# Cross attention, gated recurrence and the routing's norm and softmax as one block in one planned order, with filler products on TensorE

### What is the reference?

```python
x = x + cross_attention(layernorm(x), ctx, ctx)     # softmax((x Wq + bq)(ctx Wk + bk)^T / 32) ctx
x = x + rmsnorm(three_layers(layernorm(x)))         # below
x = x + expert_choice_ffn(layernorm(x))             # 8 experts, top 16 of 64 rows of each sequence
x = x + sixteen_head_attention(layernorm(x), ctx)
x = x + state_space_block(layernorm(x))
x = x + top2_of_8_experts(x)

def layer(x):                                       # one of the three, 128 channels, 64 steps
    x_conv = cb + sum(shifted(x, k) * cw[:, k] for k in range(4))
    r_t, i_t = sigmoid(x_conv @ wr.T + rb), sigmoid(x_conv @ wi.T + ib)
    a_t = sigmoid(log_a) ** (8.0 * r_t)
    b_t = sqrt(clip(1.0 - a_t * a_t, 1e-6)) * (i_t * x_conv)
    h = scan(a_t, b_t)                              # h_t = a_t h_(t-1) + b_t, with floors on log a
    return rmsnorm(h @ wo.T, norm_w)

affinity = softmax(layernorm(x) @ gate_w.T)         # the routing of expert_choice_ffn
```

### What was edited?

Cross attention, the recurrence and the routing's norm and softmax become one block, `stage_front`. One task list covers all three, with durations, arrivals of the loads as tasks of an engine "IO", and a table of priorities per task found by a search; `plan` (moved, with "IO" added) turns it into one order that all engines follow. Ahead of most PE tasks stand filler products (bf16, 128x128 by 128x512, into a bank that nobody reads), as many as fill 0.8 of the gap that the plan foresees, at 0.22 us each. The input gate's product goes from GpSimd to VectorE, and so does the sum of variance and epsilon in the three norms. The second piece of the weight pack is loaded from SyncE's queue behind the context instead of ScalarE's. Router and softmax run half by half. GpSimd's set-up work of the blocks now stands ahead of the first norm. The one border that is left stands behind the softmax.

```diff
--- before.py
+++ after.py
+DRAIN = {"PE": 0.18, "ACT": 0.07, "DVE": 0.07, "POOL": 0.1, "IO": 0.0}
+DUMMY = 0.22
...
+        gaps[name] = starts[name] - max([free[engine]] + [seen[other] for other in frees])
...
+def front_order():
+
+    tasks = {}
+
+    def add(what, l, u, engine, length, *needs, frees=()):
+        tasks[(what, l, u)] = (engine, length, [n for n in needs if n is not None], [n for n in frees if n is not None])
+
+    def norm(st, u, *needs):
+        add(st + "stats", 0, u, "DVE", 1.0, *needs)
+        add(st + "rstd", 0, u, "POOL", 0.72, (st + "stats", 0, u))
+        add(st + "norm", 0, u, "DVE", 0.57, (st + "rstd", 0, u))
...
+    arrive = lambda what, length, after, u=0: add(what, 0, u, "IO", length, after)
+    arrive("x_in", 4.6, None, 0)
+    arrive("x_in", 2.3, ("x_in", 0, 0), 1)
+    arrive("ctxT_in", 0.4, ("x_in", 0, 1), 0)
+    arrive("ctxT_in", 1.6, ("ctxT_in", 0, 0), 1)
+    arrive("ctx_in", 2.7, ("ctxT_in", 0, 1))
+    arrive("w_in", 2.7, ("ctx_in", 0, 0))
+    arrive("rest_in", 6.0, ("w_in", 0, 0))
+    w_in = ("w_in", 0, 0)
...
+        add("a_x", 0, u, "PE", 0.25, ("a_norm", 0, u))
+        add("a_xT", 0, u, "ACT", 0.4, ("a_x", 0, u))
+        add("a_k", 0, u, "PE", 0.87, ("ctxT_in", 0, u))
+        add("a_kT", 0, u, "ACT", 0.63, ("a_k", 0, u))
+        add("a_q", 0, u, "PE", 0.45, ("a_xT", 0, u))
+        add("a_qT", 0, u, "ACT", 0.43, ("a_q", 0, u), ("bq", 0, 0))
+        add("a_s", 0, u, "PE", 0.7, ("a_qT", 0, u), ("a_kT", 0, u))
+        add("a_top", 0, u, "DVE", 0.42, ("a_s", 0, u))
+        add("a_prob", 0, u, "ACT", 0.62, ("a_top", 0, u))
+        add("a_probT", 0, u, "PE", 0.25, ("a_prob", 0, u))
+        add("a_probT_copy", 0, u, "DVE", 0.5, ("a_probT", 0, u))
+        add("a_o", 0, u, "PE", 0.7, ("a_probT_copy", 0, u), ("ctx_in", 0, 0))
+        add("a_add", 0, u, "DVE", 0.62, ("a_o", 0, u))
+    add("rates_e", 0, 0, "ACT", 0.4, w_in)
+    add("rates", 0, 0, "DVE", 0.2, ("rates_e", 0, 0))
...
+            add("xc", l, u, "DVE", 1.85, x)
+            for g in range(2):
+                add(f"gate{g}", l, u, "PE", 0.45, ("xc", l, u))
+            for g in range(2):
+                add(f"inv{g}", l, u, "ACT", 0.37, (f"gate{g}", l, u), ("neg_bias", 0, 0) if g == 0 else ("small", 0, 0))
+                add(f"lninv{g}", l, u, "ACT", 0.32, (f"inv{g}", l, u))
+                add(f"sig{g}", l, u, "ACT", 0.32, (f"lninv{g}", l, u))
+            add("ix", l, u, "DVE", 0.42, ("sig1", l, u))
+            add("a2", l, u, "ACT", 0.38, ("sig0", l, u), ("rates", 0, 0))
+            add("left", l, u, "DVE", 0.22, ("a2", l, u))
+            add("ln", l, u, "ACT", 0.32, ("left", l, u))
+            add("root", l, u, "ACT", 0.32, ("ln", l, u))
+            add("loga", l, u, "DVE", 0.33, ("sig0", l, u), ("rates", 0, 0))
+            add("sum", l, u, "DVE", 0.64, ("loga", l, u))
+            add("step", l, u, "DVE", 0.42, ("sum", l, u))
+            add("decay", l, u, "ACT", 0.33, ("step", l, u))
+            add("drive", l, u, "DVE", 0.42, ("root", l, u), ("ix", l, u))
+            add("scan", l, u, "DVE", 0.64, ("drive", l, u), ("decay", l, u))
+            add("y", l, u, "PE", 0.45, ("scan", l, u))
+            add("square", l, u, "ACT", 0.34, ("y", l, u))
+            add("mean", l, u, "PE", 0.45, ("square", l, u))
+            add("logvar", l, u, "ACT", 0.37, ("mean", l, u))
+            add("rs", l, u, "ACT", 0.32, ("logvar", l, u))
+            add("norm", l, u, "DVE", 0.48, ("rs", l, u))
+        add("zT", 0, u, "PE", 0.25, ("norm", LAYERS - 1, u))
+        add("add", 0, u, "DVE", 0.45, ("zT", 0, u))
...
+    add("fold_w", 0, 0, "PE", 0.5, ("rest_in", 0, 0), ("neg_bias", 0, 0))
+    add("fold_copy", 0, 0, "ACT", 0.5, ("fold_w", 0, 0))
+    add("delta", 0, 0, "ACT", 0.8, ("rest_in", 0, 0))
+    for k in range(HALVES):
+        add("ones", 0, k, "POOL", 0.95, ("inT", 0, 0), ("ones", 0, k - 1) if k else None)
+    return tasks
...
+FRONT_PRIORITY = {
+    "a20_0": 19.4, "a21_0": -9.0, "a21_1": -33.4, "a22_1": 4.3, "a_k0_0": 11.1, "a_k0_1": 9.7, "a_kT0_1": -1.8,
+    "a_norm0_0": 9.5, "a_norm0_1": 1.1, "a_o0_0": -1.9, "a_o0_1": -11.5, "a_prob0_0": 9.6, "a_prob0_1": 2.3,
...
+def front_plan():
+
+    return plan(front_order(), lambda name: FRONT_PRIORITY.get(front_key(name), 0.0))
...
+    FILL = 0.8
...
+            sp.dma_start(chip.w[:, W_CUT[1]:W_CUT[2]], a["pack"][:, W_CUT[1]:W_CUT[2]]).then_inc(chip.w_in[1], 16)
...
+            def fill(task):
+
+                for _ in range(int(FILL * GAPS[task] / DUMMY)):
+                    nc.tensor.matmul(bank_f[:], warm[:, 0:P], warm[:], start=True, stop=True)
...
+                nc.tensor.matmul(bank_w[:, 0:P], chip.ones[:], chip.ones[:], start=True, stop=True)
+            pe.wait_ge(warmed, 1)
+            for task in ORDER:
+                what, l, u = task
...
+                if what not in ("a_x", "a_k") and task in GAPS:
+                    fill(task)
+                if what in ("a_x", "in", "c_x"):
+                    st, done = {"a_x": ("a_", ax_ps), "in": ("b_", in_ps), "c_x": ("c_", cx_ps)}[what]
+                    pe.wait_ge(xn_ready[st][u], 1)
+                    transposed(bank_x[u][:, 0:HALF], rows, u, done[u])
...
+                elif what == "router":
+                    pe.wait_ge(cx_sb[u], 1)
...
+                        last = nc.tensor.matmul(bank_x[u][:, HALF + t * E0:HALF + (t + 1) * E0], tiles_in(xT_c, u)[:, t, :],
+                                                chip.weight("router0"), start=True, stop=True)
+                    last.then_inc(logits_ps[u], 1)
...
-            act.wait_ge(chip.w_in[2], 16)
-            nc.scalar.activation(chip.delta[:], chip.weight("log_delta"), ACT.Exp).then_inc(delta_step, 1)
-            act.wait_ge(delta_step, 1)
...
+                elif what == "delta":
+                    act.wait_ge(chip.w_in[2], 16)
+                    nc.scalar.activation(chip.delta[:], chip.weight("log_delta"), ACT.Exp).then_inc(delta_step, 1)
...
-                if what == "ix":
-                    pool.wait_ge(sig_ready[1][u], l + 1)
-                    nc.gpsimd.tensor_tensor(g[:, cols[u]], sig[:, 1, cols[u]], xc[:, cols[u]], ALU.mult).then_inc(ix_ready[u], 1)
+                if what[2:] == "rstd":
+                    st, w = what[:2], slice(TPH * u, TPH * u + TPH)
+                    pool.wait_ge(mv_ready[st][u], 1)
+                    nc.gpsimd.tensor_tensor(chip.rstd[:, w], chip.ve[:, w], chip.neghalf[:, w], ALU.pow).then_inc(rstd_ready[st][u], 1)
...
+                elif what == "ix":
+                    dve.wait_ge(xc_ready[u], l + 1)
+                    dve.wait_ge(sig_ready[1][u], l + 1)
+                    nc.vector.tensor_tensor(g[:, c], sig[:, 1, c], xc[:, c], ALU.mult).then_inc(ix_ready[u], 1)
...
+                elif what == "shifted":
+                    dve.wait_ge(logits_ps[u], 1)
+                    logits = bank_x[u][:, HALF:HALF + TPH * E0].rearrange("p (t e) -> p t e", e=E0)
+                    steps.done(nc.vector.tensor_reduce(c_top[:, w], logits, AX_X, ALU.max))
+                    nc.vector.tensor_tensor(shifted[:, w, :], logits, c_top[:, w].unsqueeze(2).broadcast_to([P, TPH, E0]),
+                                            ALU.subtract).then_inc(shifted_ready[u], 1)
+                elif what == "shares":
+                    dve.wait_ge(raised_ready[u], 1)
+                    steps.done(nc.vector.tensor_reduce(c_total[:, w], raised[:, w, :], AX_X, ALU.add))
+                    steps.done(nc.vector.reciprocal(c_share[:, w], c_total[:, w]))
+                    nc.vector.tensor_tensor(chip.aff[:, 0:TILES * E0].rearrange("p (t e) -> p t e", e=E0)[:, w, :], raised[:, w, :],
+                                            c_share[:, w].unsqueeze(2).broadcast_to([P, TPH, E0]), ALU.mult)
 
 def stage_experts0(chip):
...
-            for u in range(HALVES):
-                pe.wait_ge(xn_ready, u + 1)
-                for t in tiles_of(u):
-                    last = nc.tensor.transpose(bank_x[0][:, t * P:(t + 1) * P], chip.xn[:, t, :], chip.ident[:])
-                last.then_inc(xT_ps, 1)
-            pe.wait_ge(xT_sb, 1)
-            for t in range(TILES):
-                last = nc.tensor.matmul(bank_x[1][:, t * E0:(t + 1) * E0], xT[:, t * P:(t + 1) * P],
-                                        chip.weight("router0"), start=True, stop=True)
-            last.then_inc(logits, 1)
-            pe.wait_ge(aff_ready, 1)
...
-            norm_both(chip, dve, steps, mv_ready, rstd_ready, xn_ready)
...
-            dve.wait_ge(logits, 1)
-            steps.done(nc.vector.tensor_reduce(top[:], scores, AX_X, ALU.max))
-            nc.vector.tensor_tensor(shifted[:], scores, along(top[:]), ALU.subtract).then_inc(shifted_ready, 1)
-            dve.wait_ge(raised_ready, 1)
-            steps.done(nc.vector.tensor_reduce(total[:], raised[:], AX_X, ALU.add))
-            steps.done(nc.vector.reciprocal(share[:], total[:]))
```

(258 more changed lines are left out.)

409 lines of the change are left out of this document (93 added, 316 removed), and 28 rows, old and new, of the table FRONT_PRIORITY.

### What does the profiler show before the change?

How to read it: one execution, slowest core, us unless ns; L and a number is a source line. 1 busy time by engine, 2 the same in 40 slices (tenths; PEclk the granted TensorE clock), 3 DMA queues, 4 the chain that set the end, 5 groups by cost and what they waited for, 6 DMA issues and landing times. The chain is left out here.

```text
span 234.5 us, 3903 instructions; the slowest of 8 cores (231.9 to 234.5 us)
## 1 busy us (share of the span) xinstructions
PE 181.5 (77%) x1377; PEld 139.4 (59%) x1377; DVE 136.9 (58%) x407; ACT 119.7 (51%) x313; POOL 40.5 (17%) x87
## 2 busy tenths in 40 slices
PE   6372437758542639989879999899599999999993
PEld 6141223325220529979733454567479999999993
DVE  1426657778735351795364765875898535844322
ACT  2350195776840413223326877883278734866550
POOL 1504021110204029950030000211411001000000
PEclk9978575555755555999999999999999999999999
DMA  6999999900000000000000000000000000000000
GB/s 132 230 333 319 345 341 334 325 12 0 0 0 1 0 0 0 4 0 3 0 0 0 4 0 3 3 1 3 0 0 3 0 0 4 1 25 0 0 3 22
DMA packets 2921, 14.37 MB, mean 61 GB/s; under 512 B 324, under 2 KB 1622, under 8 KB 2134
## 3 DMA queue, kind: packets, MB, share of 16 engines
q1 hardware_dynamic: 2342, 13.26, 17.4%
q10 hardware_dynamic: 560, 0.87, 1.7%
HBM read 13.86 MB, written 0.26 MB: 60 GB/s over the span
## 5 line engine op out<-in xcount | busy, mean ns | idle before, releaser
L1620 ACT ACTIVATE d_h<-d_bk,c_w 128x256 f32<-128x256 f32 x64 | 25.1, 476 | 17.7 <-PE d_bk L1516 17.7
L1532 PE MATMUL d_bk<-c_w,d_h 128*128 128x128 f32 x256 | 31.1, 275 | 0.0
L1532 PEld LDWEIGHTS d_bk<-c_w,d_h 128*128 128x128 f32 x256 | 29.9, 192 | 0.1
L1514 PE MATMUL d_bk<-d_fT_hi,c_w_hi 128*128 128x256 f32 x64 | 19.5, 305 | 0.0
L1777 DVE SCALAR_TENSOR_TENSOR c_x<-d_bk,d_comb,c_x 128x128 f32<-128x128 f32 x32 | 9.8, 346 | 15.6 <-PE d_bk L1532 15.6
L1554 ACT ACTIVATE d_prob<-d_bk,d_negtop 128x128 f32<-128x128 f32 x64 | 17.8, 386 | 2.0 <-PE d_bk L1395 1.6
L1515 PE MATMUL d_bk<-d_fT_lo,c_w_hi 128*128 128x256 f32 x64 | 17.9, 279 | 0.0
L1516 PE MATMUL d_bk<-d_fT_hi,c_w_lo 128*128 128x256 f32 x64 | 17.9, 279 | 0.0
L1685 DVE TENSOR_REDUCE d_negtop<-d_bk 128x4 f32<-128x512 f32 x16 | 10.6, 686 | 7.9 <-PE d_bk L1385 7.9
L597 PE MATMUL b_y<-b_h,c_w 128*128 128x256 f32 x12 | 6.5, 641 | 9.7 <-DVE b_h L732 9.7
L1514 PEld LDWEIGHTS d_bk<-d_fT_hi,c_w_hi 128*128 128x128 f32 x64 | 12.1, 189 | 0.1
(11 more groups left out here) (280 smaller groups left out, 428.7 us busy)
## 6 DMA issues: line engine op xcount, KB each, us to landing
c_w<-ffn_w SPq DMA_DIRECT2D x2, 2048.0 KB, 20.3
c_gate<-ffn_gate SPq DMA_DIRECT2D x1, 2048.0 KB, 28.6
c_up<-ffn_up SPq DMA_DIRECT2D x1, 2048.0 KB, 33.4
c_down<-ffn_down SPq DMA_DIRECT2D x1, 2048.0 KB, 38.3
c_w<-pack SPq DMA_DIRECT2D x1, 1224.0 KB, 12.7
c_w<-pack ACTq DMA_DIRECT2D x1, 594.0 KB, 9.8
c_ctx_t<-ctxT SPq DMA_DIRECT2D x2, 256.0 KB, 7.8
c_ctx_n<-ctx SPq DMA_DIRECT2D x1, 512.0 KB, 11.5
```

What stands on the lines that cost most here:

```text
L1514: nc.tensor.matmul(bank, chip.w1_hi[:, e, inner], fT_hi[:, i % 2, :], start=True, stop=False)
L1532: last = nc.tensor.matmul(answer_bank(i, t), h[:, i % 2, m, t * P:(t + 1) * P], chip.w2[:, e * M + m, :], start=(m == 0), stop=(m == M - 1))
L1620: nc.scalar.activation(h[:, i % 2, m, :], pair(bank_h[m // 2])[:, m % 2, :], ACT.Gelu, bias=chip.weight("b1")[:, e * M + m:e * M + m + 1]) ...
```

### How long did it take before?

| | us |
|---|---|
| median of 3 runs | 236.36 (236.22 to 236.9) |
| the profiled execution's own time | 236.24 |
| span of its slowest core (core 7) | 234.5 |
| busy in the span: PE, VectorE, ScalarE, GpSimd | 181.5, 136.9, 119.7, 40.5 |

### What was expected?

Up to the expert routing, latency was taken as the bound, PE at 1.2 GHz included, with no engine full. Cross attention 4.5, recurrence 6.5 and routing 1.9 sum to 12.9 us saved: 223.5 us, range 217.5 to 230.

### Did it help?

The edit cost 21.2% of the run time.

The changed kernel takes 286.49 us (median of 4 runs, 286.28 to 286.57) against 236.29 us of before, measured beside it (4 runs, 235.69 to 236.9): the ratio is 1.212, with a 95% interval of 1.209 to 1.216. It is 50 us slower.

The account below looks back on a forecast made before the run.

Parts of the forecast that it names:

- fillers that hold the clock: Recurrence: with the clock held, products of gates, state and mean shrink by half, about 1.7 us per layer and stream.
- The way to a slower result: Clock stays at 0.50: 5 us of recurrence gain lost, some 20 PE products late, 9 us more; 237.5 us; slower 0.03.
- Cross attention, 4.5 us predicted: First half goes on at about 10 us; its recurrence input comes about 6 us earlier, the second half's 3 to 4.
- Recurrence, 6.5 us predicted: From first input to last residual add, 47 us before: a layer falls from 15.6 to 13.4 us, counted as 6.5 us.
- The 15.6 us per layer: Recurrence before the change: 47 us from 24.26 to the last residual add at 71.65, taken as 15.6 per layer.
- VectorE's 11.7 us of work per layer: Recurrence: VectorE busy 0.75 of 15.6 us, near 12 with the new product; the order can't go below that.
- Norm and softmax, 1.9 us predicted: Routing, last add to transposed shares: 9.45 us becomes about 6, plus 1.5 to 2 for border and GpSimd's constants.
- The rest "should only shift earlier": What follows the routing should only shift earlier; the weights stop arriving at 47 us.
- The input gate's product, expected to add about 0.4 us per layer and stream to VectorE: Recurrence: the product adds about 0.4 us per layer and stream to VectorE and ends POOL's interference there.

### Why was the prediction wrong?

The main cause of the loss: PE was given 445 filler products instead of the 117 that stand for its own gaps. With the 328 fillers for the gaps of GpSimd, ScalarE and VectorE taken out, and nothing else changed, the kernel took 227.24 us instead of 286.49, and beat the 236.9 us of before. The 59.3 us between the two are 84% of 328 x 0.216 us = 70.8 us.

**The step that failed** was a term that the sum did not have: it put the fillers' own time at nothing. The prediction counted on "fillers that hold the clock" and took for granted that each fills a gap of PE, as the description of the change does ("Ahead of most PE tasks stand filler products"). In the diff the fill call stands in PE's loop over the order of all engines, excludes two kinds of task by name and otherwise asks only that the task has a gap, which every task has. A gap there is the idle time of the task's own engine. GpSimd had almost nothing to do in the block and so had the longest gaps: 48.27 us of idle time ahead of one 0.69 us operation in the trace, and 131 fillers in one run on PE, 28.4 us, with the next transposition's input ready all the while.

**The way to a slower result** that the prediction named was fillers at twice their length because the clock stays at 0.50 (237.5 us); any slower result had a chance of 0.03. That did not happen. The clock rose to 1.00 and stayed through the block; it was the number of fillers. The prediction had PE's order in it, but counted the length of one filler and never their sum. 445 x 0.216 us is 96 us in a block that the plan ends at 64.6 us, which can't be hidden.

The terms of the sum can be judged on the kernel with fillers for PE's own gaps alone, since there the cause is absent:

- Cross attention, 4.5 us predicted: 1.2 us on the profiled core, so the most mis-sized of the three. Over the eight cores the first half's input to the recurrence comes at 19.1 to 23.0 us (median 20.8) against 21.7 to 24.3 (median 22.2), so 1.5 us. The first half was to go on at about 10 us, ahead of the second half's key product; its scores went ahead by only 1.9 us, since in the new order too that key product comes first. And VectorE's order gave about 2 us away: from the first half's add to its norm 3.9 us pass, of which statistics and GpSimd's operation take 1.8, and the work on the weights and on the second half the rest. On three cores of the profiled execution, the profiled one among them, key products also ran at half speed (1.9 us for the first pair against about 1.0), and against the same cores before next to nothing was gained there; the cause of that is open.
- Recurrence, 6.5 us predicted: 6.6 us (47.4 to 40.8 us). That the clock shortens the products held: granted clock 1.00, a pair of products 0.67 to 0.70 us long instead of 1.22. With no filler in the block the clock was 0.50 to 0.61, the recurrence took 46.1 us on a core with a span of 230.3 us, and the kernel 234.15 us; so about 5.3 of the 6.6 us and some 7 us of the total are the clock's. The working around it did not hold. The 15.6 us per layer were a third of the whole stretch; from one layer's start to the next it was 13.5 before and 12.0 now. So VectorE's 11.7 us of work per layer, near 12 with the new product, were no limit: it worked 10.7 us of a layer of 12.07. That 6.6 came so near to 6.5 is in part luck. The trace agrees with the Trainium skill, page "TensorE: Matmul & The Clock Gate", section "What's actually happening", which has two clock levels and ties them to whether PE has been busy of late.
- Norm and softmax, 1.9 us predicted: 1.1 us (9.45 to 8.3 us). Half by half it took 5.9 us from the last add to the last share, where 6 were predicted; the border and GpSimd's constants behind it took 2.45 us, where 1.5 to 2 were counted.
- The rest "should only shift earlier": it does with the extra fillers gone (153.4 us after the transposition of the shares, as before). In the changed kernel it took 155.6 us on the slowest core.
- The input gate's product, expected to add about 0.4 us per layer and stream to VectorE and to end GpSimd's interference there: with it back on GpSimd the kernel took 228.24 us against 227.24, with overlapping intervals.

The terms add up to 12.9 us; 9.0 were there on the profiled core and 9.7 in the medians (236.89 - 227.24).

A filler's price of 0.216 us is what one can also estimate from the Trainium skill: its page "TensorE: Matmul & The Clock Gate", section "Back-to-back issue gap", gives N / 2.4 + 2.5 ns for a matmul by itself, which for 512 columns is an estimate of 215.8 ns. The trace agrees: 131 fillers in 28.27 us are 215.8 ns each. For a stream of weight load and matmul pairs the same section gives about 131 ns at 512 columns. The trace differs, and the measurement decides: each filler here is such a pair, and their mean is 215.8 ns.

### What carries over to other kernels?

Count filler work as a sum, not one by one: number times price, against the idle time of the engine that has to do it. A filler belongs only ahead of a task of the engine that runs it, and a loop over a shared order must ask whose task it has; one engine with little to do has long gaps, and here brought 194 of the 445 fillers. When one group of cheap instructions heads the page, look for the waits that end right behind its longest run, here 28.4 us of fillers ahead of a 0.38 us transposition. Read the length of a repeated stage from one start to the next: a third of the stretch of three layers was 15.6 us where a layer took 13.5, and a bound built on it was too high.

### What did the runs show of the hardware?

In the changed kernel six cores lost the clock once more, late in a stage that the diff doesn't touch, and two did not. Columns as in a window above. Core 1 (span 284.7 us) and core 3 (281.0 us) of the same execution, the same stretch:

```profile
210.00:225.00 15.00, 12.46 (x48) 8.38 (x47) 11.30 (x36) 6.23 (x15) 4.35 (x8) 0.77 0.00 0
```

```profile
210.00:225.00 15.00, 12.29 (x67) 9.17 (x66) 13.27 (x50) 9.08 (x22) 4.79 (x9) 1.00 0.00 1
```

In the stretch that does this work in the kernel before (162 to 177 us) the granted clock was 1.00. Core 3 had transposed the shares at 127.7 us and core 1 at 129.1, so 1.4 of the 3.7 us between their ends were there earlier and about 2.3 fit this dip. Why it falls on one core and not on the other was not tried; it is some 2 us of the 50.
